# Input scales of the third and fourth FFN tile move between the second tile's quarters

## The edit

VectorE computes the input scales of the third tile behind the second tile's first product, no longer behind the first tile's hidden scales, and those of the fourth tile behind the second tile's second product and the magnitude of its first quarter, no longer behind the first product. ScalarE scales the third tile's input behind the second tile's second silu and the fourth tile's behind the third, where it was the first and the second. TensorE's and GpSimd's streams stay as they are.

```diff
@@ ScalarE
                     if n == 0 and tt:
                         scale_h(tt - 1)
-                    if tt == 1 and n < 2:
-                        ff_scale_x(n + 2)
+                    if tt == 1 and n in (1, 2):
+                        ff_scale_x(n + 1)
                     if n == H_AFTER[tt] and tt:
                         take_h(tt - 1)
@@ VectorE
                     if (tt, n) in X_AFTER:
                         take_x(X_AFTER.index((tt, n)) + 1)
-                    if (tt, n) == (1, 0):
-                        x_scales(3)
                     if n:
                         magnitude(tt, n - 1)
+                    if (tt, n) in X_SCALES_AFTER:
+                        x_scales(X_SCALES_AFTER.index((tt, n)) + 2)
                 magnitude(tt, NI - 1)
                 h_scales(tt)
-                if tt == 0:
-                    x_scales(2)
@@ constants
 X_AFTER = [(0, 1), (1, NI - 1), (2, 0)]
+X_SCALES_AFTER = [(1, 0), (1, 1)]
```

## The computation

```python
def _act_quant(x):
    scale = 127.0 / jnp.clip(jnp.max(jnp.abs(x), axis=-1, keepdims=True), 1e-05)
    return jnp.clip(jnp.round(x * scale), -128.0, 127.0) / scale

def _bitlinear(x, w):
    return jnp.einsum('bsi,oi->bso', _act_quant(x), _weight_quant(w))

def _L0_ffn_ref(x, w_gate, w_up, w_down):          # hidden 512, inner 2048
    gate = jax.nn.silu(_bitlinear(x, w_gate))
    up = _bitlinear(x, w_up)
    return _bitlinear(gate * up, w_down)

x = x + _L0_ffn_ref(_layernorm(x), w_gate, w_up, w_down)
```

## Baseline

| | before |
|---|---|
| time, median of 2 runs | 406.32 us (405.42 to 407.23) |
| the profiled execution's own time | 405.04 us |
| its span, slowest core | 403.2 us |
| spans of the 8 cores | 399.6 to 403.2 us |
| PE busy | 369.9 us, 92% |
| DVE busy | 318.0 us, 79% |
| ACT busy | 229.4 us, 57% |
| POOL busy | 112.4 us, 28% |
| granted TensorE clock, mean of the slowest core | 0.996 |

### Its profile

One profiled execution on the slowest core, in us unless ns is written; L12 is line 12 of the kernel. 1 busy time (PEld: TensorE's weight loads), 2 busy tenths in 40 slices (PEclk: granted clock), 3 DMA queues, 4 the chain that ended last, 5 costly groups with the idle time before them and its releaser, 6 DMA issues.

```text
span 403.2 us, 5127 instructions; the slowest of 8 cores (399.6 to 403.2 us)
## 1 busy us (share of the span) xinstructions
PE 369.9 (92%) x1804; PEld 274.1 (68%) x1810; DVE 318.0 (79%) x567; ACT 229.4 (57%) x427; POOL 112.4 (28%) x121
## 2 busy tenths in 40 slices
PE   0599899999999999999999999989899799989995
PEld 0467688888888647778888878858676358644442
DVE  4899999893999996995849066788899785788662
ACT  4766999665544404758525076524688951455571
POOL 1102035040113343000040000029689761712221
PEclk9999999999999999999999999999999899999999
DMA  7975209934018330748772999904644561000001
GB/s 179 287 220 164 66 3 247 326 124 104 0 40 243 109 80 3 206 98 239 191 229 50 276 307 302 264 2 110 205 141 172 173 197 49 1 2 1 27 26 52
DMA packets 27800, 55.58 MB, mean 138 GB/s; under 512 B 1280, under 2 KB 1664, under 8 KB 27776
## 3 DMA queue, kind: packets, MB, share of 16 engines
q1 hardware_dynamic: 27776, 55.27, 47.4%
HBM read 54.22 MB, written 1.05 MB: 137 GB/s over the span
## 4 chain that ended last, share of the span: by engine, by line
PE 58%; DVE 17%; issue 7%; DMA 7%; ACT 6%; POOL 3%; SPq 1%; POOLq 0%; DVEq 0%; ACTq 0%
PE ps L1668 10%; PE ps L2012 5%; PE ps L1900 5%; PE ps L1830 5%; PE ps L1739 4%; PE ps L1652 4%; PE ps L1657 4%; PE ps L1653 4%; DMA raw<-in_w_down 3%; PE ps L1875 3%; DMA raw<-in_w_gate 3%; PE ps L1834 2%; PE ps L2098 2%; PE ps L1642 2%; DVE w_lo L1121 2%
## 5 line engine op out<-in xcount | busy, mean ns | idle before, releaser
L1121 DVE TENSOR_TENSOR w_lo<-raw,w_hi 128x2048 fp32r<-128x2048 f32 x14 | 32.0, 2283 | 8.3 <-ACT w_hi L749 8.3
L1652 PE MATMUL ps<-tm_x_hi,w_hi 128*128 128x512 f32 x80 | 32.1, 401 | 1.2 <-ACT tm_x_hi L801 1.2
L836 ACT ACTIVATE raw<-raw 128x2048 f32<-128x2048 f32 x12 | 23.0, 1913 | 16.0 <-DMA raw<-in_w_down 16.0
L1653 PE MATMUL ps<-tm_x_hi,w_lo 128*128 128x512 f32 x80 | 31.6, 394 | 0.0
L749 ACT ACTIVATE w_hi<-raw 128x2048 fp32r<-128x2048 f32 x14 | 26.8, 1922 | 7.5 <-DMA raw<-in_w_key 3.1
L1830 PE MATMUL ps<-cm_x_hi,w_hi 128*128 128x512 f32 x64 | 25.5, 398 | 1.2 <-DVE cm_rl L1358 1.2
L995 ACT ACTIVATE xa_E<-ps,nm 128x128 f32<-128x128 f32 x64 | 22.7, 393 | 6.3 <-DVE nm L1481 6.3
L1900 PE MATMUL ps<-w_hi,cm_k_hi 128*128 128x512 f32 x64 | 25.0, 390 | 0.0
L1830 PE MATMUL ps<-cm_x_hi,w_lo 128*128 128x512 f32 x64 | 25.0, 390 | 0.0
L1900 PE MATMUL ps<-w_lo,cm_k_hi 128*128 128x512 f32 x64 | 24.9, 389 | 0.0
L1900 PE MATMUL ps<-w_hi,cm_k_lo 128*128 128x512 f32 x64 | 24.9, 389 | 0.0
(11 more groups left out here) (254 smaller groups left out, 1056.4 us busy)
## 6 DMA issues: line engine op xcount, KB each, us to landing
raw<-in_w_gate SPq DMA_DIRECT2D x8, 1024.0 KB, 7.4
raw<-in_w_up SPq DMA_DIRECT2D x8, 1024.0 KB, 6.7
raw<-in_w_down SPq DMA_DIRECT2D x8, 1024.0 KB, 7.4
raw<-in_w_value SPq DMA_DIRECT2D x5, 1024.0 KB, 7.8
raw<-in_w_key SPq DMA_DIRECT2D x4, 1024.0 KB, 8.0
tm_xi<-in_x SPq DMA_DIRECT2D x2, 1024.0 KB, 12.2
raw<-in_w_q SPq DMA_DIRECT2D x2, 1024.0 KB, 8.0
raw<-in_w_o SPq DMA_DIRECT2D x2, 1024.0 KB, 6.6
```

Source lines behind the costliest of these rows:

```text
L836: s.activation(w, w, ACT.Abs, accum_out=sums[:, i // NI, i % NI:i % NI + 1]).then_inc(mag_done, 1)
L1121: v.tensor_tensor(w_lo[n % RING][:, :, :], raw[home[i]][:, :, :], w_hi[n % RING][:, :, :].bitcast(F32), ALU.subtract).then_inc(lo_done, 1)
L1652: mm(out[:, 0:N[c]], w_hi[i][:, k, cols], xh[k], start=k == 0, stop=False)
L1653: mm(out[:, 0:N[c]], w_lo[i][:, k, cols], xh[k], start=False, stop=False)
```

## Measured

Run time went up by 0.58%.

| | before | after |
|---|---|---|
| time, median | 405.14 us (42 runs) | 407.80 us (43 runs) |
| ratio to before, 95% interval | | 1.0058 (1.0046 to 1.0069) |
| profiled execution: own time, slowest core's span | 405.04 us, 403.2 us | 408.72 us, 406.9 us |
| PE, DVE, ACT, POOL busy | 369.9, 318.0, 229.4, 112.4 us | 370.3, 318.2, 229.3, 111.8 us |

By the ratio the kernel is slower by about 2.4 us; the medians differ by 2.7 us. In a few executions of either kernel the cores of one die show a lower clock and the time is up to 46 us longer; they are in the medians and not in the ratios and counts of executions here. No engine has more to do: what grew is waiting, and one stretch of slow matmuls. The two profiled cores started the FFN at different times, so rows are compared from a common point: ScalarE's scaling of the first tile's hidden values (L1045), which the change does not touch.

A forecast was written before the change was run, and what follows sets the result against it. The prediction took TensorE's program order, with its waits for VectorE's product and ScalarE's copies, to bound the stretch. It summed 0 gained and about 1.3 us added to 407.6 us, range 406.0 to 408.8.

The forecast's parts named there:

- That the early product brings nothing: Second tile's first product: TensorE's 1.12 us wait goes, but the unchanged ScalarE and GpSimd chain takes it; 0 gained.
- How late the copies are: ScalarE's copies of the first tile's transposed hidden values begin at about 367.0 instead of 365.61, 1.3 to 1.4 us later.
- That the delay reaches the end undiminished: TensorE resumes at 368.1 instead of 366.76; almost no idle time until about 388 us could take the delay up.
- The step that failed: The sum at TensorE: 0 gained and about 1.3 us added, with no term for a slower down projection.
- The rival: Fourth tile's scales ready while ScalarE still works, copies not held up, 1.12 us wait saved: 405.2 us; no separate chance given.

## Review

### Why the direction was right and the size too small

The kernel became slower because VectorE now computes the fourth tile's input scales later, and ScalarE, which needs them for a scaling, stands still there with ready work behind it: the copies that feed the first tile's down projection. TensorE's wait for these copies grew from 0.58 to 2.25 us. That costs 1.35 us on every core, and on six of eight cores of the profiled execution the granted clock then fell from 2.4 to 1.2 GHz for part of the down projection, which costs another 1.6 us. Together the time rose by a factor of 1.0058 (1.0046 to 1.0069), about 2.4 us; the medians are 405.14 and 407.80 us. With the copies put ahead of that scaling and nothing else altered, the loss was gone: 404.28 us against 405.18 for the kernel before.

Point by point:

- **That the early product brings nothing.** The prediction said that TensorE's wait of 1.12 us for VectorE's product would go, and that the chain of hidden values over ScalarE and GpSimd would take the gain. The profiled core reached this part 0.81 us later than the one before the change did, so 0.81 us is added to starts of before. Measured so, the gate matmuls of the second tile's last quarter begin 0.34 us earlier (364.77 against 364.30 + 0.81 us): TensorE now waits 0.15 and 0.51 us for GpSimd instead of 1.12 us for VectorE. The 0.34 us went into the wait for the copies, so nothing of it reached the end. Right for this kernel. It is not true of VectorE's order as such. Take as the gate stretch the time from the first to the last gate matmuls of the FFN, 37.35 us before. With ScalarE's half of the change alone, where VectorE's product is as late as before and TensorE does not wait for the copies, it was 36.77 us; with the early product and the copies ahead of the fourth tile's scaling it was 36.28 us.
- **How late the copies are.** Forecast: ScalarE's scaling of the fourth tile starts 1.9 us later and the copies 1.3 to 1.4 us later. Measured: 1.91 us (367.04 against 364.32 + 0.81) and 1.34 us. Right. The Trainium skill, "TensorE: Matmul & The Clock Gate", section "Architectural detail: the array is 16× 32×32, not 1× 128×128", states that ScalarE and VectorE work their queues strictly in order. The trace agrees: the transposes for the copies had ended by 364.9 us, and ScalarE was idle for 2.06 us until 367.04 us ahead of a scaling whose result the copies do not use.
- **That the delay reaches the end undiminished.** The gate stretch grew by 1.35 us on the cores whose clock stayed up. With matmuls put into TensorE's wait, so that only the delay was left, the cores showed 1.34 us, and the time was 406.28 us against 405.18. Right.
- **The term that was missing.** The step that failed is that only the delay was summed: the down projection was taken to last as long as before. It took 3.62 us before, and 5.0 to 5.3 us on six cores after. The granted clock over this stretch was 0.68 on such a core and 1.00 on one that kept it. The cause is TensorE's wait: filling it with eight matmuls whose result is thrown away brought all cores back to 3.62 us; and in the kernel before, with its old order, two extra copies on ScalarE that made the wait 2.19 us slowed five of eight cores in the same way (407.58 us against 405.18). The Trainium skill, "TensorE: Matmul & The Clock Gate", section "What's actually happening", says that the gate sets the clock by how busy TensorE has been recently. By that rule a long wait makes what follows slow, and both of these runs agree.
- **The range and the rival.** 406.0 to 408.8 us held the time, but the forecast of 407.6 us rested on a base of 406.32 us from two runs; with more runs the base was 405.14 us. The forecast rise of 1.3 us was about half of the measured one. That the forecast time lies 0.2 us from the measured one is therefore luck: a base 1.2 us too high and a rise about 1.1 us too small cancel. The rival (fourth tile's scales ready while ScalarE is still busy, 405.2 us) fails here: ScalarE idles 2.06 us for them.

Which half of the change costs is also settled. With VectorE's later scales alone the kernel took 410.34 us against 405.18; with ScalarE's later scaling alone it took 404.35 against 404.97. The later scaling on ScalarE softens what the later scales on VectorE do, and would be a small gain without them.

What stays open is why, after the same wait of 2.25 us, two of the eight cores keep their clock. The wait, TensorE's work in the 40 us ahead of it and that behind it are the same on all.

### What to carry to other kernels

Before moving work later on one engine, look at the engine that consumes it and at what stands behind the consumer in that engine's program: an idle consumer with ready work behind it is the real price, and exchanging the two instructions there can turn the loss into a gain (here 407.8 us into about 404.3). Where a change lengthens a wait of TensorE by a microsecond or two, look at the granted clock of the stretch behind the wait, core by core; the delay may be only half of the cost. A removed wait brings only what the next chain leaves of it: here the chain over ScalarE and GpSimd left 0.34 of 1.12 us.

### What the runs showed of the hardware

- A wait of TensorE of 2.2 us made the clock fall to its lower level on six of eight cores in one profiled execution (2.25 us) and on five of eight in another, of a kernel without the change (2.19 us). Ahead of it TensorE had worked 38 us without a wait; the last 6 us held waits of 0.15 and 0.51 us in the first and one of 1.12 us in the second. With 3.82 us it was seven of eight, and the cost was 1.3 to 2.7 us instead of 1.6. A wait of 1.12 us, with one of 0.58 us behind it, did not do it on any core of the profiled execution of the kernel before: the down projection there took 3.62 us on all eight.
- Cores with the same program, and the same wait to 0.01 us, fall or do not fall. The Trainium skill, "TensorE: Matmul & The Clock Gate", section "What's actually happening", says of the slow matmuls at a kernel's start that their number varies between runs of one kernel. The spread here (down projection 3.62 us on two cores, 5.04 to 5.30 us on six) is of that kind, between cores of one execution and in the middle of the kernel.
